# Relative-position attention on one core: values and output sums in one PSUM bank, another order of a round, scores three pairs ahead

## The edit

The output sums move from bank 7 to bank 5, beside the values; the transposed output moves from bank 4 to bank 7, so queries and keys have bank 4 alone. A round on TensorE becomes values, transposes, reads, scores, queries or keys, back, in place of scores, queries or keys, transposes, values, reads, back. Scores run three pairs ahead in place of two, the output transpose two pairs behind in place of three. VectorE takes values first and the normalisation last, one pair behind. ScalarE reads out before the exponential; the places of queries and keys in the rounds shift on both engines. New waits: values wait for the output of three pairs before, and reads for the values of two pairs ahead. The waits of queries and keys on the read-out, and of the output transpose on queries and keys, go.

```diff
-    AHEAD = 2
-    BACK = 3
+    AHEAD = 3
+    BACK = 2
...
-        pQK, pV, pE, pO = banks[:, 4, :], banks[:, 5, 0:P], banks[:, 6, :], banks[:, 7, 0:CH * PICK]
-        pOT = banks[:, 4, 0:P]
+        pQK, pV, pE, pO = banks[:, 4, :], banks[:, 5, 0:P], banks[:, 6, :], banks[:, 5, P:P + CH * PICK]
+        pOT = banks[:, 7, 0:P]
...
# ScalarE
             for n in range(-AHEAD, COUNT + BACK):
+                if 0 <= n - BACK - 1:
+                    read_out(n - BACK - 1)
                 if 0 <= n + 1 < COUNT:
                     exponential(n + 1)
-                if 0 <= n - BACK - 1:
-                    read_out(n - BACK - 1)
-                g = (n + PAIRS) // PAIRS
-                if 0 < g < GROUPS and n >= 0:
-                    if n % PAIRS == 0:
-                        queries(g)
-                    if n % PAIRS == 1:
-                        keys(g)
+                if (n + 5) % PAIRS == 0 and 0 < (n + 5) // PAIRS < GROUPS:
+                    queries((n + 5) // PAIRS)
+                if (n + 4) % PAIRS == 0 and 0 < (n + 4) // PAIRS < GROUPS:
+                    keys((n + 4) // PAIRS)
                 if 0 <= n < COUNT:
                     transposed(n)
...
# VectorE
-            for n in range(-AHEAD, COUNT + 2):
-                if 0 <= n - 2 < COUNT:
-                    denominators(n - 2)
-                    normalised(n - 2)
+            for n in range(-AHEAD, COUNT + 1):
+                if 0 <= n + 1 < COUNT:
+                    values(n + 1)
                 if 0 <= n + 2 < COUNT:
                     scores(n + 2)
                     maxima(n + 2)
-                if 0 <= n + 1 < COUNT:
-                    values(n + 1)
+                if 0 <= n - 1 < COUNT:
+                    denominators(n - 1)
+                    normalised(n - 1)
...
# TensorE
             def queries(g):
                 reuse(pe, s["f_kh"], g, 1)
-                if (g - 1) * PAIRS > BACK:
-                    pe.wait_ge(s["f_read"], done((g - 1) * PAIRS - BACK - 1))
...
             def keys(g):
                 pe.wait_ge(s["f_q"], done(g))
-                if (g - 1) * PAIRS >= BACK:
-                    pe.wait_ge(s["f_read"], done((g - 1) * PAIRS - BACK))
...
             def values(n):
                 reuse(pe, s["f_vh"], n, 1)
+                reuse(pe, s["f_O"], n, 3)
...
             def reads(n):
                 pe.wait_ge(s["f_ET"], done(n))
                 pe.wait_ge(s["f_vh"], done(n))
+                pe.wait_ge(s["f_vh"], done(min(n + 2, COUNT - 1)))
                 reuse(pe, s["f_O"], n, 1)
...
             def back(n):
                 pe.wait_ge(s["f_O"], done(n))
                 reuse(pe, s["f_read"], n, 1)
-                t = n + BACK
-                if t // PAIRS + 1 < GROUPS and t % PAIRS == 0:
-                    pe.wait_ge(s["f_q"], done(t // PAIRS + 1))
-                if t // PAIRS + 1 < GROUPS and t % PAIRS == 1:
-                    pe.wait_ge(s["f_kh"], done(t // PAIRS + 1))
...
             for n in range(-AHEAD, COUNT + BACK):
-                if 0 <= n + 2 < COUNT:
-                    scores(n + 2)
-                g = (n + PAIRS) // PAIRS
-                if 0 < g < GROUPS and n >= 0:
-                    if n % PAIRS == 0:
-                        queries(g)
-                    if n % PAIRS == 1:
-                        keys(g)
+                if 0 <= n + 1 < COUNT:
+                    values(n + 1)
                 if 0 <= n < COUNT:
                     transposes(n)
-                if 0 <= n + 1 < COUNT:
-                    values(n + 1)
                 if 0 <= n - 1 < COUNT:
                     reads(n - 1)
+                if 0 <= n + 3 < COUNT:
+                    scores(n + 3)
+                if (n + 5) % PAIRS == 0 and 0 < (n + 5) // PAIRS < GROUPS:
+                    queries((n + 5) // PAIRS)
+                if (n + 4) % PAIRS == 0 and 0 < (n + 4) // PAIRS < GROUPS:
+                    keys((n + 4) // PAIRS)
                 if 0 <= n - BACK < COUNT:
                     back(n - BACK)
```

## The computation

```python
heads = jnp.einsum('ibd,ed->ibe', wn, Wqkv)          # wn: layer norm of w
q_h, k_h, v_h = jnp.split(heads, 3, axis=-1)         # each (qlen, bsz, N_HEAD, D_HEAD)
...
AC = jnp.einsum('ibnd,jbnd->ijbn', q_h + r_w_bias, k_h)
BD = _rel_shift(jnp.einsum('ibnd,jnd->ijbn', q_h + r_r_bias, r_k))
attn_score = (AC + BD) * scale
attn_prob = jax.nn.softmax(attn_score, axis=1)
attn_vec = jnp.einsum('ijbn,jbnd->ibnd', attn_prob, v_h)
attn_vec = attn_vec.reshape(qlen, bsz, N_HEAD * D_HEAD)
attn_out = jnp.einsum('ibe,de->ibd', attn_vec, Wo)
return w + attn_out
```

## Baseline

| | before |
|---|---|
| median of 3 executions | 2054.99 us (2050.05 to 2057.49) |
| profiled execution, its own time | 2053.76 us |
| its span | 2052.1 us, 47209 instructions |
| busy over the span: TensorE matmul, weight load | 1704.3 us (83%), 1487.0 us (72%) |
| VectorE, ScalarE, GpSimd | 1117.6 us (54%), 875.4 us (43%), 790.7 us (39%) |
| first and last addition of `BD` to scores (`f_S`) | at 1264.9 and 1460.2 us |
| 1300 to 1450 us, 150 us: TensorE, VectorE, ScalarE, GpSimd busy | 129.21, 101.35, 81.18, 48.99 us |
| granted TensorE clock in these 150 us | 0.92 |
| `f_mx`, maxima (L1612), mean | 686 ns |
| `f_rden`, reciprocals (L1628), mean | 203 ns |
| `f_O`, normalised output (L1635), mean | 292 ns |
| values, 8 matmuls (L1693), at full clock | 0.45 us from start to end |
| output transpose (L1728), at full clock | 0.30 us |
| `f_q`, eviction of queries (L1544), mean | 687 ns |

### Its profile

How to read it: one execution, slowest core, us unless ns; L and a number is a source line. 1 busy time by engine, 2 the same in 40 slices (tenths; PEclk the granted TensorE clock), 3 DMA queues, 4 the chain that set the end, 5 groups by cost and what they waited for, 6 DMA issues and landing times. The chain is left out here.

```text
span 2052.1 us, 47209 instructions
## 1 busy us (share of the span) xinstructions
PE 1704.3 (83%) x14383; PEld 1487.0 (72%) x14383; DVE 1117.6 (54%) x3547; ACT 875.4 (43%) x1800; POOL 790.7 (39%) x840
## 2 busy tenths in 40 slices
PE   5888419999999999999999597888866409999990
PEld 3555319999999999999999364555655408888880
DVE  2788816666656665666565693776577701222214
ACT  2655314444444444444444384555411104444440
POOL 6888741111111111111111352333278744554550
PEclk9989759999999999999999798998866559999995
DMA  5333231221222222222221474222111027666647
GB/s 131 111 104 101 67 91 47 54 59 47 54 55 50 58 52 49 61 49 49 61 49 34 130 277 150 84 85 83 29 41 39 16 67 217 182 173 164 167 124 252
DMA packets 227940, 190.61 MB, mean 93 GB/s; under 512 B 27428, under 2 KB 197447, under 8 KB 225779
## 3 DMA queue, kind: packets, MB, share of 16 engines
q1 hardware_dynamic: 198880, 147.16, 26.6%
q0 software_dynamic: 20224, 32.04, 5.1%
q10 hardware_dynamic: 8594, 8.40, 1.2%
HBM read 112.60 MB, written 85.24 MB: 96 GB/s over the span
## 5 line engine op out<-in xcount | busy, mean ns | idle before, releaser
L1048 POOL DMA_INDIRECT YT<-e_y_t,e_place x152 | 148.5, 977 | 698.2 <-DVE e_y_t L1175 681.5
L1065 PE MATMUL ps<-e_xT,e_w1s 128*128 128x128 f32 x2432 | 323.1, 276 | 0.4 <-ACT e_xT L1124 0.4
L1071 PE MATMUL ps<-e_xT,e_w3s 128*128 128x128 f32 x2432 | 322.2, 276 | 0.0
L1087 PE MATMUL ps<-w,e_g_t 128*128 x2432 | 321.3, 275 | 0.0
L1117 ACT ACTIVATE e_gate_t<-ps 128x512 f32<-128x512 f32 x304 | 181.5, 597 | 285.0 <-PE ps L1065 285.0
L1065 PEld LDWEIGHTS ps<-e_xT,e_w1s 128*128 128x128 f32 x2432 | 297.7, 193 | 0.6 <-ACT e_xT L1124 0.6
L1071 PEld LDWEIGHTS ps<-e_xT,e_w3s 128*128 128x128 f32 x2432 | 297.0, 193 | 0.0
L1087 PEld LDWEIGHTS ps<-w,e_g_t 128*128 128x128 f32 x2432 | 295.7, 192 | 0.2 <-issue 0.2
L1161 DVE TENSOR_TENSOR e_g_t<-e_gate_t,ps 128x512 f32<-128x512 f32 x304 | 209.2, 688 | 105.6 <-PE ps L1071 103.6
L2147 POOL DMA_INDIRECT YT<-i_y_t,i_place x160 | 155.4, 971 | 177.9 <-DVE i_y_t L2205 87.4
L1143 DVE COPY e_w3s<-w 128x512 f32 x304 | 130.1, 428 | 165.8 <-issue 165.1
(11 more groups left out here) (275 smaller groups left out, 2659.5 us busy)
## 6 DMA issues: line engine op xcount, KB each, us to landing
i_w<-in_L_ffn_W SPq DMA_DIRECT2D x64, 512.0 KB
f_bd<-BD SPq DMA_DIRECT2D x128, 128.0 KB, 2.7
BD<-d_pos SPq DMA_DIRECT2D x15, 1024.0 KB, 4.9
XS<-filler SPq DMA_DIRECT2D x38, 325.0 KB, 4.5
w<-in_L_ffn_W SPq DMA_DIRECT2D x48, 256.0 KB
e_x<-XS SPq DMA_DIRECT2D x152, 70.0 KB
YT<-filler SPq DMA_DIRECT2D x38, 256.0 KB, 4.4
i_x<-XS SPq DMA_DIRECT2D x64, 130.0 KB
```

Of the source, the lines that this page charges most:

```text
L1048: nc.gpsimd.indirect_dma_start(out=YT0, out_offset=bass.IndirectOffsetOnAxis(ap=place[:, n % RING:n % RING + 1], axis=0), in_=y[:, n % RIN ...
L1065: last = nc.tensor.matmul(p1[p][:, bass.ts(c, P)], w1s[:, p, bass.ts(c, P)], xT[:, m % 2, :], start=True, stop=True)
L1071: last = nc.tensor.matmul(p3[p][:, bass.ts(c, P)], w3s[:, p, bass.ts(c, P)], xT[:, m % 2, :], start=True, stop=True)
L1087: last = nc.tensor.matmul(py[p][:, 0:D], g[:, p, c, :], w2[:, bass.ds(e, 1), c, :].rearrange("p o d -> p (o d)"), start=(c == 0), stop=(c ...
```

## Expected

TensorE was taken to set the pace where the change acts. A mean period of four pairs growing from 12.4 to 13.8 us, 1.4 x 16 = 22 us more, gave 2077 us, between 2058 and 2096.

## On the chip

Slower: a run takes 3.3% more time than it did.

The changed kernel takes 2126.28 us (median of 4 executions, 2122.31 to 2129.03). Its ratio to the kernel before is 1.0327, with a 95% interval of 1.0286 to 1.0369: 3.3% slower. The kernel before had a median of 2056.24 us in the 4 executions (2050.05 to 2061.74) beside it; the ratio of the two medians, 1.034, lies inside the interval. The forecast was 2077 us, between 2058 and 2096.

What follows compares the result with a forecast made beforehand.

Steps and rivals of the forecast that it cites:

- The direction: Whole kernel: slower was given a chance of 0.78, within 0.5% 0.12 and faster 0.10.
- a gain of 20 us would be taken back: TensorE before the queries: removing the read-out wait gains about 1.4 us in each of 15 groups; two new waits cancel it.
- ScalarE's order makes TensorE wait behind queries and keys: ScalarE evicts queries and keys before the transposed exponentials; TensorE waits 0.69 + 0.58 and 1.27 + 0.58 us, about 0.5 hidden.
- The forecast's terms: TensorE's waits for ScalarE: 0.69 + 0.58 us after queries, 1.27 + 0.58 after keys, about 0.5 us of other work hiding them.
- Values and normalisation become serial through the shared bank: Plain round: VectorE's five operations, 2.29 us, plus 0.45 for the values' matmuls make 2.74 us, against 2.15 before.
- The full-clock period of 13.5 us: Four pairs at full clock: queries' round 3.1 us, keys' 4.05, the one behind it 3.6, plain 2.75.
- With the same loss the new one is 13.8: Mean period: the 0.3 us lost to half clock before is added unchanged to 13.5 us; 12.4 before.
- some 10 to 20 us: Whole kernel: the time added if more idle time lowered the clock.
- The strongest way to a faster kernel: ScalarE's evictions hidden after all: period 11.7 us, about 8 us saved, or 12 with less half clock: 2043 us; faster had 0.10.

## Looking back

### Why the prediction was right or wrong

The cause of the outcome: the new order leaves TensorE idle for 2.9 us of a period of 14.0 (11.07 us busy), mostly in two waits of 0.85 and 1.43 us for ScalarE, which evicts queries and keys before the copy that TensorE needs, the rest in short waits that include the one for VectorE's normalisation. This costs time directly, and it costs TensorE's clock, which was granted 0.50 from 1380 to 1480 us. Of the 65 us that 15 periods grew, 29 are longer periods at full clock and 34 the half clock. With ScalarE's copy put first, and nothing else altered, the kernel took 2053.9 instead of 2126.3 us. ScalarE's waits are not the whole cause of the clock's fall: with them left in place and VectorE dividing before it takes the maxima, 0.27 us less in a period, the kernel took 2086.8 us and lost the clock only in part or not at all.

- **The direction, and that a gain of 20 us would be taken back: right.** The wait of 1.38 us for the read-out went, and the kernel became slower.
- **ScalarE's order makes TensorE wait behind queries and keys: right, and the larger of the two mechanisms as far as they were measured.** The forecast's terms (0.69 + 0.58 and 1.27 + 0.58 us, less 0.5 hidden) give waits of 0.8 and 1.35; the trace shows 0.85 and 1.43. Removing both took 1.7 us off each period (14.0 to 12.3).
- **Values and normalisation become serial through the shared bank: right.** A plain round of 2.74 us was forecast, 2.82 measured. Shortening this chain by dividing before the maxima, with ScalarE's order already mended, saved only 0.54 us a period, 8.3 us in all (2053.9 to 2045.7). The chain's whole cost was not measured: a plain round was then 2.55 us, still above the 2.10 and 2.20 of the kernel before.
- **The full-clock period of 13.5 us: a little short, 14.0 measured.** The rounds forecast as 3.1, 4.05, 3.6 and 2.75 took 3.34, 4.03, 3.82 and 2.82. The queries' round is 0.24 us of this, and it is TensorE's own work, sized too low: from 1353.35 to 1356.68 us TensorE was busy 3.20 of 3.33 us. The round behind the keys is another 0.22, of which the longer wait (1.43 instead of 1.35) is 0.08; the rest stays open. 0.5 us over 15 periods is 7.5 us.
- **"With the same loss the new one is 13.8": the step that failed.** The 0.3 us a period that the old kernel lost to half clock was carried over as if it did not depend on the change. It was 9.9 us in 15 periods before, which is already 0.7 a period, and 43.9 after, 2.9 a period. Even the allowance for more idle time, "some 10 to 20 us", was at most three fifths of the 34 us that it came to. When 8 repeated 128x128 transposes were added to each period behind the queries and keys, the clock stayed full and the kernel took 2079.4 us, which is 2 us from the forecast of 2077. That nearness is partly luck: the forecast's period was 13.5 us and 0.3 for lost clock, this kernel's 14.0 and nothing lost. But it shows that the schedule's own cost had been worked out about right, and that the miss of 49 us is nearly all the clock.
- **The strongest way to a faster kernel, ScalarE's evictions hidden after all, at 2043 us:** it did not happen here, and it had been put too low. Its saving of about 8 us doesn't follow from its periods: 16 x (12.06 - 11.7) is 5.8. With the copy put first, which hides the evictions, the period was 12.3 us and not 11.7, longer than the 12.06 before, and the kernel took 2053.9 us. Only with VectorE dividing before the maxima as well did it come to 11.8 us and 2045.7.

The trace of the kernel before already had the warning. Its clock was 0.97 from 1300 to 1350 us but 0.83 from 1400 to 1450; in two of the falls, looked at in the timeline, the half clock shows right behind the idle 1.38 us before the queries. In one of them the transposes behind the queries take 1.06 us, where 0.65 is their time at full clock:

```profile
1362.64 0.65 PE L1703 MATMUL ps<-ident,f_E 128*128 128x128 f32 x4
...
1366.41 1.24 PE L1661 MATMUL ps<-wnT,f_wq 128*128 128x512 f32 x2 [1.39 <-ACT readT L1570]
1367.44 1.06 PE L1703 MATMUL ps<-ident,f_E 128*128 128x128 f32 x4
```

A clock that falls once every few periods has no reserve, and a change that adds idle time should be priced with the period at half clock. For this kernel that is 20.26 us instead of 14.0.

What stays open is what exactly decides the clock. TensorE's busy time in a full-clock period orders the runs only roughly. Each row below the first and without "before" is the changed kernel with one edit:

| kernel | busy of period, us | longest wait, us | clock lost from 1295 us on, in the profiled execution unless said |
|---|---|---|---|
| changed | 11.07 of 14.0 | 1.43 | 115 us on end at half, and again from 1500 us |
| + VectorE divides before the maxima | 11.07 of 13.73 | 1.43 | none; mean clock lower in three other executions |
| + extra transposes in the other two rounds | 11.87 of 14.42 | 1.43 | a short fall in every third period |
| before | 10.27 of 12.06 | 1.38 | 6 periods lengthened by 1.3 us or more |
| + only keys behind the copy | 11.09 of 13.0 | 0.85 | none |
| + extra transposes behind queries and keys | 11.94 of 14.0 | 0.89 | none |
| + copy before queries and keys | 11.12 of 12.3 | 0.33 | none |

Neither the share nor the longest wait alone sorts them: the kernel before loses clock at 85% busy, while two variants with 85% and shorter waits do not, and the variant in which VectorE divides before the maxima keeps it, in one execution, with a wait of 1.43 us. Adding the 8 transposes in the rounds without the long waits instead, where these stay, took the kernel to 2091.3 us: the clock then fell only briefly, so both the waits and the work beside them bear on it. Why the changed kernel, once at half clock, did not recover for 115 us although TensorE was shown 92% busy was not tried apart either.

### What to carry to other kernels

When two products' order is moved on the engine that makes them, move their evictions on the other engine in the same way: TensorE had the transposes ahead of queries and keys, ScalarE had them behind, and this cost 72 us of 2126. Where TensorE's granted clock already falls now and then in the stage, price every microsecond of new idle time twice, once as a wait and once at half clock. If idle time can't be removed, harmless repeated matmuls in it are worth a test: here they gave back 47 us.

### What was not expected of the hardware

- Adding work made the kernel faster: 8 repeated transposes in each period of four pairs (64 pairs in all), in the rounds with queries and keys, took it from 2126.3 to 2079.4 us at the same full-clock period of 14.0 us, with the clock held at 1.00 from 1275 us to the end of the stage.
- Idle times of at most 1.43 us, between stretches of two and more microseconds of matmuls, were enough for the clock to fall to 0.50. The Trainium skill's page "TensorE: Matmul & The Clock Gate", section "A second HAM failure mode: psum-queue depth-cycling", describes a kernel whose frequent short idle times between groups of matmuls made the clock go back and forth. The trace of the kernel before agrees: with a wait of 1.38 us in each period its clock fell and came back in 6 of 15 periods. The changed kernel, with waits of 0.85 and 1.43 us, fell and stayed at half for 115 us.
- Half clock can keep itself up. In the changed kernel TensorE was busy without a shown gap from 1395.56 us to 1408.64, at half clock, and was still granted 0.50 afterwards. With 8 more transposes in each period and the same waits the falls ended after a few microseconds.
